# A four-layer graph network on one core: the polynomial layer as U = A h, then V0 + A² V1

## The edit

Layer 1 is regrouped. A group's h is kept in natural order too (`nat`, split into a high part on ScalarE and a low part on VectorE). `propagate` makes U = (A h) transposed from it, `direct` and `hopped` make V0 = h w0 + U w1 and V1 = h w2 + U w3 side by side, and `second_hop` adds A² V1 to V0. A² is made once in the set-up (`square`) and split as A was. U and V1 are split as the sums were. The orders of all engines' bodies are changed with it: layer 3's end moves to the next step, GpSimd takes `inv_std(2)`, the diagonal and `inv_std(3)` before the masks and a layer-0 `inv_std` between them, and VectorE's and the tail's orders follow.

```diff
-        z2 = [halves(f"z{n}", [P, TG, D]) for n in range(HOPS)]
+        sqT2 = halves("sqT", [P, T, N])
+        nat2 = halves("nat", [P, TG, D])
+        u2 = halves("u", [P, GB, N])
+        v2 = halves("v", [P, TG, D])
...
-        def z_place(hop):
-
-            return wide[1][:, :, (HOPS - hop) % 2, :]
+        u_place = bank[1][1].rearrange("p (b i) -> p b i", b=GB)
+        v_place, y_place = wide[1][:, :, 0, :], wide[1][:, :, 1, :]
...
-        t_bank = [bank[0][0], bank[0][1], bank[2][0], bank[3][0]]
+        t_bank = [bank[0][0], bank[1][0], bank[2][0], bank[3][0]]
...
-            nc.gpsimd.tensor_copy(w_hop[:, HOPS, :], w_raw[:, :, 0])
-            for n in range(1, HOPS + 1):
-                last = nc.gpsimd.tensor_tensor(w_hop[:, HOPS - n, :], w_raw[:, :, n], w_raw[:, :, n + HOPS], ALU.add)
+            nc.gpsimd.tensor_copy(w_hop[:, 1, :], w_raw[:, :, 0])
+            for n, slot in ((2, 0), (3, 2), (1, 3)):
+                last = nc.gpsimd.tensor_tensor(w_hop[:, slot, :], w_raw[:, :, n], w_raw[:, :, n + HOPS], ALU.add)
...
-            def body(s, layer3=True, next_group=True):
+            def body(s, layer3=True, out3=True, next_group=True):
+                inv_std(2, s - 2)
+                if out3:
+                    add_diagonal(s - 4)
+                if layer3:
+                    inv_std(3, s - 3)
                 masked(0, s)
-                masked(1, s)
                 if next_group:
                     inv_std(0, s + 1)
+                masked(1, s)
+                pair_low(s - 2)
                 inv_std(1, s)
-                if layer3:
-                    pair_low(s - 2)
-                    add_diagonal(s - 3)
-                inv_std(2, s - 1)
-                inv_std(3, s - 2)
+                pair_low_rest(s - 2)
...
+            inv_std(2, NG - 2)
+            add_diagonal(NG - 4)
+            inv_std(3, NG - 3)
+            pair_low(NG - 2)
             inv_std(2, NG - 1)
+            pair_low_rest(NG - 2)
             add_diagonal(NG - 3)
             inv_std(3, NG - 2)
+            pair_low(NG - 1)
+            pair_low_rest(NG - 1)
...
+            def nat_high(g):
+
+                act.wait_ge(xn_ok[1], g + 1)
+                nc.scalar.activation(nat2[0][:], xn[1][:], ACT.Relu).then_inc(nat_hi_ok, 1)
...
-            def high_part(n, g, halved=False):
+            def u_high(g):
+
+                act.wait_ge(u_done, g + 1)
+                copy(u2[0][:], u_place).then_inc(u_hi_ok, 1)
+
+            def v_high(g, halved=False):
...
-                    copy(by_it(z2[n][0][:])[:, its], z_place(n + 1)[:, its]).then_inc(z_hi_ok[n], 1)
+                    act.wait_ge(v_done, g + 1 + more)
+                    copy(by_it(v2[0][:])[:, its], v_place[:, its]).then_inc(v_hi_ok, 1)
...
-            def body(s, layer3=True, next_group=True):
-                if layer3:
+            def body(s, project=True, layer3=True, next_group=True):
+                if project:
                     copy_g(s)
-                high_part(2, s - 1)
-                if layer3:
+                u_high(s - 1)
+                if project:
                     copy_hv(s)
                 scores(0, s)
-                high_part(1, s - 1)
+                v_high(s - 1)
                 relu_t(2, s - 2)
                 scores(1, s)
                 if layer3:
...
                 if next_group:
                     act.wait_ge(t_done[0], s + 1)
                     normalise_0(s + 1)
-                high_part(0, s - 1)
                 if layer3:
                     h1_high(s - 3)
                     h0_scaled(s - 3)
                 pair_low_high(s - 2)
+                nat_high(s)
                 if next_group:
                     relu_t(0, s + 1)
                 relu_t(1, s)
...
+            act.wait_ge(setup["sq_t"], 1)
+            copy(sqT2[0][:], v_place).then_inc(setup["sqT_hi"], 1)
...
-            def z_low(n, g, halved=False):
-                low_part(z2[n], z_place(n + 1), z_hi_ok[n], z_ok[n], g, halved)
+            def square_low():
+                dve.wait_ge(setup["sqT_hi"], 1)
+                nc.vector.tensor_tensor(sqT2[1][:], v_place, sqT2[0][:].bitcast(fp32),
+                                        ALU.subtract).then_inc(setup["sqT_lo"], 1)
+
+            def nat_low(g):
+
+                dve.wait_ge(nat_hi_ok, g + 1)
+                nc.vector.scalar_tensor_tensor(nat2[1][:], xn[1][:], 0.0, nat2[0][:].bitcast(fp32), ALU.max,
+                                               ALU.subtract).then_inc(nat_ok, 1)
+
+            def u_low(g):
+                dve.wait_ge(u_hi_ok, g + 1)
+                nc.vector.tensor_tensor(u2[1][:], u_place, u2[0][:].bitcast(fp32), ALU.subtract).then_inc(u_ok, 1)
+
+            def v_low(g, halved=False):
+                low_part(v2, v_place, v_hi_ok, v_ok, g, halved)
...
-                    dve.wait_ge(z_done[0], g + 1 + more)
-                    add_to_x(1, g, z_place(0)[:, its], its)
+                    dve.wait_ge(y_done, g + 1 + more)
+                    add_to_x(1, g, y_place[:, its], its)
...
-            def body(s, layer3=True, next_group=True):
+            def body(s, layer3=True, out3=True, next_group=True):
+                relu_low(1, s - 1)
+                u_low(s - 1)
+                normalise(2, s - 2)
+                if layer3:
+                    moments(3, s - 3, x_ok[2], s - 2)
+                if out3:
+                    layer3_out(s - 4)
+                if next_group:
+                    moments(0, s + 1, s_x, s * 32 + 64)
                 if layer3:
                     normalise(3, s - 3)
-                z_low(1, s - 1)
-                if next_group:
-                    moments(0, s + 1, s_x, s * 32 + 64)
+                v_low(s - 1)
                 pair_scores(s - 2)
                 if layer3:
                     relu_low(3, s - 3)
                 attention_out(s)
                 pair_sums(s - 2)
                 moments(1, s, x_ok[0], s + 1)
-                z_low(0, s - 1)
+                layer1_out(s - 1)
                 if layer3:
                     h1_low(s - 3)
-                else:
-                    pair_low_full(s - 2)
                 normalise(1, s)
-                if not layer3:
-                    pair_low_rest(s - 2)
-                layer1_out(s - 1)
-                relu_low(1, s)
                 moments(2, s - 1, x_ok[1], s)
+                nat_low(s)
                 layer2_out(s - 2)
-                if next_group:
-                    moments(3, s - 2, x_ok[2], s - 1)
-                z_low(2, s, halved=not next_group)
-                normalise(2, s - 1)
-                if not next_group:
-                    z_low(1, s, halved=True)
-                    moments(3, s - 2, x_ok[2], s - 1)
-                if layer3:
-                    layer3_out(s - 3)
...
             normalise(1, 0)
+            square_low()
+
+            nat_low(0)
...
             pair_vectors()
-            relu_low(1, 0, bank[1][0])
+            relu_low(1, 0)
             edge_values()
-            z_low(2, 0)
-            z_low(1, 0)
+            u_low(0)
+            v_low(0)
             edge_softmax()
-            z_low(0, 0)
             attention_out(1)
             moments(1, 1, x_ok[0], 2)
             layer1_out(0)
+            normalise(1, 1)
...
-            normalise(1, 1)
+            nat_low(1)
             edge_transposed()
-            relu_low(1, 1, bank[1][0])
-            normalise(2, 0)
-            z_low(2, 1)
...
+            relu_low(1, NG - 1)
+            normalise(2, NG - 2)
+            u_low(NG - 1)
+            moments(3, NG - 3, x_ok[2], NG - 2)
+            layer3_out(NG - 4)
             normalise(3, NG - 3)
-            z_low(0, NG - 1, halved=True)
+            v_low(NG - 1, halved=True)
             pair_scores(NG - 2)
             layer1_out(NG - 1, halved=True)
-            relu_low(3, NG - 3)
             moments(2, NG - 1, x_ok[1], NG + 1)
             pair_sums(NG - 2)
+            relu_low(3, NG - 3)
             normalise(2, NG - 1)
-            pair_low_full(NG - 2)
-            pair_low_rest(NG - 2)
             h1_low(NG - 3)
...
-            def transposes(n, g, to_bank=None):
+            def transposes(n, g):
                 pe.wait_ge(xn_ok[n], g + 1)
-                bk = tiles((to_bank or t_bank[n])[:])
+                if n == 1:
+                    bank_read(x_ok[1], g)
+                bk = tiles(t_bank[n][:])
...
-            def horner_adj(hop, it):
+            def square():
 
                 for jt in range(T):
-                    last = mm_split(z_place(hop)[:, it, :], [a[:, jt, it * P:(it + 1) * P] for a in adjT2],
-                                    [p[:, jt * GB:(jt + 1) * GB, :] for p in z2[hop]], False, jt == T - 1)
+                    for kt in range(T):
+                        last = mm(v_place[:, jt, :], adj_nat[:, kt, jt * P:(jt + 1) * P], adjT[:, kt, :],
```

(222 more changed lines are left out.)

14 lines of the change are left out of this document (2 added, 12 removed).

## The computation

```python
h = relu(layernorm(x)); x = x + attention(h, adj, q, k, v)     # layer 0
h = relu(layernorm(x)); x = x + chebyshev(h, adj, weight_1)    # layer 1, the one changed
h = relu(layernorm(x)); x = x + pair_attention(h, adj, ...)    # layer 2
h = relu(layernorm(x)); x = x + learnt_adjacency(h, adj, ...)  # layer 3
def chebyshev(h, adj, W):      # W is 128 x 128 x 7
    parts = [h, A h, A A h, A A A h (with A = adj), and the same three again]
    return einsum('bnik,iok->bno', stack(parts), W)
# so with W0, W1+W4, W2+W5, W3+W6 as four weights w0..w3:
#   y = h w0 + A h w1 + A^2 h w2 + A^3 h w3
```

## The kernel as it stood

| what | before |
|---|---|
| device time, median of 3 runs | 418.53 us (417.57 to 419.98) |
| profiled execution: span from first to last instruction | 416.9 us |
| granted TensorE clock, mean of the span | 0.988 |
| PE (matmul) busy | 390.3 us, 94% |
| DVE (VectorE) busy | 338.6 us, 81% |
| ACT (ScalarE) busy | 211.3 us, 51% |
| POOL (GpSimd) busy | 202.1 us, 48% |

### One profiled run, no edit

The page is one execution under the profiler, slowest core; times in us unless marked ns, Lnnn a source line. Parts: engine busy times, 40 slices in busy tenths (PEclk is TensorE's granted clock), DMA queues, the critical chain, the costliest instruction groups (busy, mean ns, idle before and its releaser), DMA issues.

```text
span 416.9 us, 9004 instructions
## 1 busy us (share of the span) xinstructions
PE 390.3 (94%) x2906; PEld 356.2 (85%) x2906; DVE 338.6 (81%) x1193; ACT 211.3 (51%) x497; POOL 202.1 (48%) x274
## 2 busy tenths in 40 slices
PE   7788999999999999999999999999999999999877
PEld 6668888898979899898989897989989898887756
DVE  2985778979797988979797979888797978778883
ACT  3726254655656555546455565555464655423221
POOL 4623242565463647383655636373737464433132
PEclk9879999999999999999999999999999999999998
DMA  6232200000000000000000000000000000000001
GB/s 170 76 95 84 88 16 1 2 0 26 0 25 0 25 0 0 25 0 25 0 25 0 25 0 25 0 15 10 0 25 0 25 2 25 2 25 2 1 27 51
DMA packets 19551, 9.83 MB, mean 24 GB/s; under 512 B 1744, under 2 KB 19408, under 8 KB 19536
## 3 DMA queue, kind: packets, MB, share of 16 engines
q1 hardware_dynamic: 18832, 9.18, 7.6%
q10 hardware_dynamic: 704, 0.46, 0.5%
HBM read 5.44 MB, written 4.19 MB: 23 GB/s over the span
## 4 chain that ended last, share of the span: by engine, by line
PE 68%; DVE 16%; issue 6%; ACT 5%; SPq 1%; DMA 1%; DVEq 1%; POOL 1%
PE wide L970 33%; PE bank2b L970 10%; PE bank0b L970 10%; DVE xn L609 9%; PE bank0a L970 5%; PE bank2a L970 4%; PE wide L978 2%; ACT z_hi L398 2%; PE bank0b L978 2%; PE bank0a L978 2%; DMA x_all<-in_x_dram 1%; DVE stats L593 1%; POOL rstd L269 1%; DVE x_all L744 1%; ACT p L465 1%
## 5 line engine op out<-in xcount | busy, mean ns | idle before, releaser
L265 POOL TENSOR_TENSOR var_eps<-meanvar,eps_t 128x4 f32<-128x4 f32 x64 | 14.0, 219 | 136.3 <-DVE meanvar L600 136.3
L609 DVE TENSOR_SCALAR xn<-x_all,meanvar,rstd 128x128 f32 (+1 forms) x192 | 69.9, 428 | 1.4 <-POOL rstd L269 1.3
L269 POOL TENSOR_TENSOR rstd<-var_eps,minus_half 128x4 f32<-128x4 f32 x64 | 65.4, 1022 | 3.8
L307 POOL TENSOR_TENSOR pT<-exp_s,adjT 128x512 f32<-128x512 f32 x32 | 40.8, 1276 | 49.8 <-ACT exp_s L443 49.8
L593 DVE BATCH_NORM_STATS2 stats<-x_all 128x6 f32 (+1 forms) x256 | 55.3, 278 | 6.0 <-DMA x_all<-in_x_dram 4.2
L970 PE MATMUL wide<-z_hi,adjT_hi 128*128 128x256 f32 x192 | 58.1, 302 | 0.7 <-DVE z_lo L809 0.6
L970 PE MATMUL wide<-z_hi,adjT_lo 128*128 128x256 f32 x192 | 54.3, 283 | 0.0
L970 PE MATMUL wide<-z_lo,adjT_hi 128*128 128x256 f32 x192 | 54.2, 282 | 0.0
L398 ACT ACTIVATE z_hi<-wide 128x512 fp32r<-128x512 f32 (+1 forms) x51 | 29.2, 572 | 31.6 <-PE wide L970 31.6
L970 PE MATMUL wide<-w_hop_hi,hT_hi 128*128 128x256 f32 x128 | 42.6, 333 | 2.6 <-DVE hT_lo L823 1.6
L809 DVE TENSOR_TENSOR z_lo<-wide,z_hi 128x512 fp32r<-128x512 f32 (+1 forms) x51 | 32.9, 647 | 10.1 <-ACT z_hi L398 10.1
(11 more groups left out here) (195 smaller groups left out, 1112.8 us busy)
## 6 DMA issues: line engine op xcount, KB each, us to landing
x_all<-in_x_dram SPq DMA_DIRECT2D x32, 128.0 KB, 2.2
out_dram<-x_all SPq DMA_DIRECT2D x32, 128.0 KB, 1.8
w_raw<-in_L_gnn_weight_dram SPq DMA_DIRECT2D x1, 448.0 KB, 5.8
adj_nat<-in_adj_dram ACTq DMA_DIRECT2D x1, 256.0 KB, 6.3
w<-in_L_gnn_W_dram SPq DMA_DIRECT2D x2, 64.0 KB, 4.6
q_nat<-in_L_gnn_q_dram ACTq DMA_DIRECT2D x1, 64.0 KB, 2.3
k_nat<-in_L_gnn_k_dram ACTq DMA_DIRECT2D x1, 64.0 KB, 2.5
v_sb<-in_L_gnn_v_dram ACTq DMA_DIRECT2D x1, 64.0 KB, 6.3
```

The source lines that it names most:

```text
L265: nc.gpsimd.tensor_tensor(var_eps[n][:], meanvar[n][:, :, 1], eps_t[:], ALU.add).then_inc(var_eps_ok[n], 1)
L269: nc.gpsimd.tensor_tensor(rstd[n][:], var_eps[n][:], minus_half[:], ALU.pow).then_inc(rstd_ok[n], 1)
L307: nc.gpsimd.tensor_tensor(pT[:, b], exp_s[:, b], adjT[:], ALU.mult).then_inc(pT_ok[b], 1)
L609: last = nc.vector.tensor_scalar(xn[n][:, t, :], x_all[:, g, t, :], meanvar[n][:, t, 0:1], rstd[n][:, t:t + 1], ALU.subtract, ALU.mult)
```

## On the chip

Change in run time: +5.7%.

The changed kernel takes 443.6 us (439.65 to 444.49, four runs) beside 419.25 us for the kernel before: ratio 1.057, 95% interval 1.052 to 1.063. The profiled execution has a span of 441.7 us, 24.8 us more than before.

What follows compares the result with a forecast made beforehand. TensorE was taken to bound the step; a gain of 1.4 to 1.6 us over some fourteen steps gave 20 to 22 us, less about 2 us of set-up, tail about even: 399 us, range 391 to 411.

Steps and rivals of the forecast that it cites:

- TensorE was to bound the step: Mid-kernel step of 22.73 us: TensorE, busy 74.32 of 76 us, bounds it; twelve matmuls fewer save 1.43 us.
- VectorE's work per step was to stay: Each step: three low parts of about 0.66 us become three others, so VectorE's work stays at 19.2 to 19.6 us.
- VectorE was to fill about half of U's round trip: Each step's loop from h's low part over U's matmuls (1.43 us) to U's low part: VectorE fills about half.
- The one that was expected to stay: VectorE's wait before layer 3's low part, 1.00 us in the kernel before, was expected to continue.
- The way to the slower side: GpSimd's diagonal and inverse deviations before the masks delay attention over 1.5 us a step; about 423 us; slower 0.06.
- Set-up and tail were to cost little: Outside the loop: A squared and its split cost about 2 us in set-up; the tail about breaks even.
- some fourteen full steps: The step gain of 1.4 to 1.6 us, over this many steps, was to give 20 to 22 us.
- the 21.1 to 21.3 that were forecast for it: The new mid-kernel step in us, a gain of 1.4 to 1.6 us on 22.73 us.

## Review

### Why the prediction was wrong

The forecast was 399 us, twenty faster; the kernel took 443.6 us, 24 slower. The main cause: in the middle of this kernel a step is as long as one round of VectorE's fixed order, and the change made that round 1.46 us longer, 22.73 to 24.19 us, by wait and by overlap, while the 1.43 us that it saved on TensorE were hardly on the round. With nothing but layer 3's moments moved ahead of U's low part in VectorE's order the changed kernel took 419.9 us, no slower than before; with three GpSimd operations of the loop cut to a column, two of which ran beside normalisings, and the order kept, 425.9 us; with both, 409.8 us and a step of 21.55 us. That VectorE's work and waits add up to the step would not show it by itself, since any engine's do. What shows it is the kernel with the GpSimd operations cut: 1.45 us less work on VectorE shortened the step by 1.49 us and left its two large waits at 1.39 and 1.05 us. They are waits for round trips that VectorE itself starts.

- **TensorE was to bound the step, so that twelve matmuls less are 1.43 us less.** This is the step that failed first. It was read from TensorE's 74.3 busy us of 76 and its 68% of the chain. In the old kernel, with only twelve matmuls a step taken out, the step fell by 0.34 us and the program to 412.3 us. TensorE was busy nearly all the time and yet had little to give: its path from step to step already ran through VectorE's normalisings. With the matmuls gone it waited 1.42 us a step for normalised tiles, where it had waited 0.56, and one normalising grew by 0.39 us beside a GpSimd operation. VectorE's load was also read too low: from start to start it needed 22.73 - 2.29 = 20.4 us a step, all but its waits, and not the 19.4 us of its busy time. That alone would still have left room for 1.43 us; but of the 2.29 us of waits 1.67 stayed. The Trainium skill's page "Perfetto Trace Analysis", in "Identifying the Most-Contended Engine", takes the engine of the highest occupancy for the one to optimise first, with TensorE judged by its matmul work against the peak and by the busy share of its weight loads. The weight loads were 85% busy and VectorE 81%, so by these two shares it was TensorE; what a saving there is worth, the page does not say.

- **VectorE's work per step was to stay.** The instructions did, their times did not. The new orders put a large GpSimd operation beside each of the three normalisings of a step, where one of three had one for more than its first 0.2 us: 4.32 to 5.39 us, and 84.7 in place of 69.9 us over the program. With two of the overlaps taken away these two normalisings fell from 2.07 and 1.60 to 1.12 and 1.10 us, and the step fell by all of it, 1.49 us. Counting operations per engine without asking what runs beside them left out 1.07 us of each step. Whether GpSimd's new order or VectorE's brought them together was not tried.

- **VectorE was to fill about half of U's round trip.** The loop was seen: low part of h, U's matmuls, U's high part, U's low part. But in the new order only two VectorE operations stand between, and it waited 1.39 us each step. A second wait, 1.05 us, came with layer 3's normalising placed right before the pair scores: TensorE waits 1.78 us for the normalised tiles and then VectorE for the products that TensorE could not begin. The one that was expected to stay, 1.00 us before layer 3's low part, nearly vanished (2.1 us in the whole program). In sum the waits rose by 0.53 us a step. Filling the first with layer 3's moments gave 1.63 us a step, the wait and a part of an overlap. Filling the second as well, with layer 3's normalising moved up, gave nothing (22.69 us in place of 22.56): the 1.05 us of wait went, but that normalising came to lie fully beside a mask, 0.70 us more, and a four-column operation took 0.51 us more beside the second mask.

- **The way to the slower side was to be GpSimd's new order, which makes the masks and with them the attention late, 423 us.** The side was right and the engine in part, the mechanism was not. No wait of TensorE for the masks shows in the middle of the changed kernel, and VectorE waits only 0.23 us a step for GpSimd's results. GpSimd did its harm by when it works, and not by when it delivers.

- **Set-up and tail were to cost little.** About 2 us and nothing were forecast, and some fourteen full steps, where twelve run at the loop's pace. The first pair products come 1.3 us late, the first step costs 3.8 us more, and what comes behind the last full step 3.1 us more, 8.2 us of the 24.8 in all. These were not tried alone, and their cause stays open; the moved line took about 1.6 us off the first step and 2.6 off the tail as well.

The matmuls saved by the regrouping were there to be had: with VectorE's round mended in both places the step was 21.55 us, near the 21.1 to 21.3 that were forecast for it, and TensorE was busy for 74.7 us of 76 again. That kernel leaves work out on GpSimd, so it shows where the gain was lost, and is not a time for the whole computation. Of the kernels that do all of the work with the regrouping, the best took 419.9 us, the same as the kernel before.

### What to carry to other kernels

Before pricing work taken off the busiest engine, add up the next engine's start-to-start times and its waits over one step: those waits bound what the saving can be worth, and part of them may stay (2.29 us here, of which 0.62 us closed, for a step shorter by 0.34 us). In a software pipeline with fixed orders, a new order must be read on every engine as a ring: for each operation, what stands between it and the result that it needs, and what runs beside it on the engine that can hold it up. A wait on the engine that is the ring can be worth its full length, and a single independent operation put into it can pay for the whole change; but an operation moved out of a wait may land beside a slow neighbour and lose what it gained.

### What the runs showed of the hardware

A normalising of four 128x128 tiles from and to the on-chip memory takes 1.11 us alone and 1.4 to 2.1 us beside a large GpSimd operation, and the time is lost in one piece. In the changed kernel the first of the four tiles shows it:

```profile
213.35 1.30 DVE L636 TENSOR_SCALAR xn<-x_all,meanvar,rstd 128x128 f32 x1 [0.23 <-POOL rstd L271]
```

It took 1.30 us where one takes about 0.34, and ended at 214.65, just behind GpSimd's operation that ran from 213.28 to 214.56 us. The other way round, a small GpSimd addition that takes 0.20 us took 0.55 when it began under VectorE's low part of the natural h (216.76 us, while that ran from 216.59 to 217.25). The Trainium skill's page "SBUF — State Buffer", in "Who interferes with whom", says that a scalar-operand operation such as the normalising, where it runs in a two-port mode, contends with GpSimd for a shared port pair, that one with two inputs from that memory contends with a GpSimd operation that reads it, and that the later one waits until the first is done. The trace agrees for both: 1.30 us and 0.55 us, each ending just behind the other engine's operation. That the normalising ran in such a mode no row says.
